# A selective-scan kernel: in-place split in PSUM, half-unit sum table, y addition on VectorE, zero matmuls

### Which function is being tuned?

```python
# 8 images of 64x64x96; D_INNER 192, D_STATE 16, DT_RANK 6, K = 4 scan directions
x_dbl = einsum('bkdl,kcd->bkcl', xs, x_proj_w)
dts, Bs, Cs = split(x_dbl, [6, 16, 16])
delta = softplus(einsum('bkrl,kdr->bkdl', dts, dt_proj_w) + dt_proj_b)
for l in range(4096):                       # for each direction k
    h = exp(delta[l] * A) * h + (delta[l] * u[l]) * B[l]
    y[l] = einsum('bkdn,bkn->bkd', h, C[l])
y = y + xs * D                              # then the four directions are added
...                                         # before: group norm, input projection, depthwise conv, SiLU
...                                         # after: norm, gate, output projection, attention, feed-forward
```

### What was edited?

The projection stays in PSUM: ScalarE makes the first bfloat16 part straight from PSUM, VectorE (no longer GpSimd) subtracts it in place in PSUM, and the later parts read PSUM. A table gives how many half units (512 columns) TensorE sums at each step, and the four matmuls of the next tile's projection stand at four different steps. The matmuls that put earlier y into PSUM and ScalarE's copies of y are removed; VectorE adds the sum to y, with the skip term in the first direction. At four steps of each tile, TensorE adds four zero matmuls (bfloat16, 512 columns) to the y bank. Preparation steps also move between positions in the tile.

```diff
-def summed_at(v):
-
-    if v < U0 // 2:
-        return v + 5
-    if v < U0:
-        return v + 4
-    return v + 5 if v < U0 + U1 // 2 else v + 4
-
+def halves_in(v):
+
+    if v % U in (4, 20):
+        return 0
+    if v % U in (15, 23):
+        return 4
+    return 3 if v % 2 else 1
+
+
+SUM_FROM = 5
+SUM_STEPS = U
...
-            def project(m, tile):
-
-                if tile.s == 0:
-
-                    pe.wait_ge(conv_act, m * PER["conv_act"] + 16)
-                    pe.wait_ge(in_copied, m * PER["in_copied"] + 16)
-                else:
-                    pe.wait_ge(delta_ready, m * PER["delta_ready"] + tile.s * 2)
-                for q in range(2):
-                    pe.matmul(bank(MB + q), wx0[:, tile.k, :], tile_of(xa, slice(0, P), tile.k, tile.pos, q, 2),
-                              start=True, stop=False)
-                    mm = pe.matmul(bank(MB + q), wx1[:, tile.k, :],
-                                   tile_of(xb, slice(0, DH), tile.k, tile.pos, q, 2), start=False, stop=True)
-                mm.then_inc(proj_ready, 1)
+            def project(m, tile, pieces):
+
+                for piece in pieces:
+                    q = piece // 2
+                    if piece == 0 and tile.s == 0:
+                        pe.wait_ge(conv_act, m * PER["conv_act"] + 16)
+                        pe.wait_ge(in_copied, m * PER["in_copied"] + 16)
+                    elif piece == 0:
+                        pe.wait_ge(delta_ready, m * PER["delta_ready"] + tile.s * 2)
+                    if piece % 2 == 0:
+                        pe.matmul(bank(MB + q), wx0[:, tile.k, :],
+                                  tile_of(xa, slice(0, P), tile.k, tile.pos, q, 2), start=True, stop=False)
+                    else:
+                        mm = pe.matmul(bank(MB + q), wx1[:, tile.k, :],
+                                       tile_of(xb, slice(0, DH), tile.k, tile.pos, q, 2), start=False, stop=True)
+                    if piece == 3:
+                        mm.then_inc(proj_ready, 1)
...
-                def earlier_y(tile, half):
-
-                    rows = slice(0, DH) if half else slice(0, P)
-                    buf, w_ = ((xb if half else xa, dskip[rows, half, rows]) if tile.k == 0
-                               else (y1 if half else y0, ident[rows, rows]))
-                    for q in range(2):
-                        pe.matmul(ps[rows, YB + q, :], w_, tile_of(buf, rows, tile.k, tile.pos, q, 2),
-                                  start=True, stop=False)
-
-                def sum_y(tile, u, parts):
+                def sum_y(tile, u, q):
 
                     half = half_of(u)
-                    if u in (0, U0) and 0 in parts:
-                        if tile.s * 2 + half > 0:
-                            pe.wait_ge(y_taken, b * PER["y_taken"] + tile.s * 2 + half)
-                        pe.sem_inc(passed, 1)
-                        earlier_y(tile, half)
-                    pe.wait_ge(p_done, b * PER["p_done"] + tile.s * U + u + 1)
-                    for q in parts:
-                        p = cp[:, u % CR, q * T:(q + 1) * T]
-                        if half == 0:
-                            m = pe.matmul(bank(YB + q), ident[:, :], p, start=False, stop=(u == U0 - 1))
-                        else:
-                            m = pe.matmul(ps[0:DH, YB + q, :], fold[:, :], p, start=False, stop=(u == U - 1))
-                    if 1 in parts:
+                    if u in (0, U0) and q == 0 and tile.s * 2 + half > 0:
+                        pe.wait_ge(y_taken, b * PER["y_taken"] + tile.s * 2 + half)
+                    if q == 0:
+                        pe.wait_ge(p_done, b * PER["p_done"] + tile.s * U + u + 1)
+                    p = cp[:, u % CR, q * T:(q + 1) * T]
+                    if half == 0:
+                        m = pe.matmul(bank(YB + q), ident[:, :], p, start=(u == 0), stop=(u == U0 - 1))
+                    else:
+                        m = pe.matmul(ps[0:DH, YB + q, :], fold[:, :], p, start=(u == U0), stop=(u == U - 1))
+                    if q == 1:
                         m.then_inc(y_summed, 1)
 
-                def summed_in(v):
-
-                    due = [unit(v - lag) for lag in (5, 4)]
-                    return [(t, u) for t, u in due if t is not None and summed_at(u) - u == v - t.s * U - u]
+                def add_zeros(half, count):
+
+                    n = DH if half else P
+                    for _ in range(count):
+                        pe.matmul(ps[0:n, YB, :], zerob[:, 0:n], sel_b[:, 0:4, :].rearrange("p u n -> p (u n)"),
+                                  start=False, stop=False)
+
+                summed = [0]
...
-                    if v % 2:
-                        for tn_, un in summed_in(v - 1)[-1:]:
-                            sum_y(tn_, un, (1,))
-                        for tn_, un in summed_in(v):
-                            sum_y(tn_, un, (0, 1))
-                    else:
-                        for tn_, un in summed_in(v)[:-1]:
-                            sum_y(tn_, un, (0, 1))
-                        for tn_, un in summed_in(v)[-1:]:
-                            sum_y(tn_, un, (0,))
+                    if v >= SUM_FROM:
+                        for n in range(summed[0], summed[0] + halves_in(v)):
+                            tn_, un = unit(n // 2)
+                            sum_y(tn_, un, n % 2)
+                        summed[0] += halves_in(v)
...
-                            if v == 4:
-                                project(b, nxt)
-                            if v == 12:
+                            if v in (1, 3, 4, 5):
+                                project(b, nxt, ((0, None, 1, 2, 3)[v - 1],))
+                            if v == 11:
                                 project_dt(b, nxt, 0)
-                            if v == 18:
+                            if v == 17:
                                 project_dt(b, nxt, 1)
+                        if v in (7, 9, 13):
+                            add_zeros(0, 4)
+                        if v == 21:
+                            add_zeros(1, 4)
...
-                act.copy(proj[0:96 + 4 * R, :], pair(MB, 96 + 4 * R)).then_inc(proj_copied, 1)
+                act.copy(proj[:, :], pair(MB, 2 * NS)).then_inc(proj_copied, 1)
                 if tile.s >= 2:
                     act.wait_ge(b_ready, m * PER["b_ready"] + (tile.s - 1) * NV)
-                act.wait_ge(proj_copied, m * PER["proj_copied"] + tile.s + 1)
-                act.copy(stack[:, tile.s % 2, :], proj[0:96 + NDT, :]).then_inc(hi_ready, 1)
+                act.copy(stack[0:96 + 4 * R, tile.s % 2, :], pair(MB, 96 + 4 * R)).then_inc(hi_ready, 1)
 
             def middle(m, tile):
                 act.wait_ge(rest_ready, m * PER["rest_ready"] + tile.s + 1)
-                act.copy(stack[0:32, tile.s % 2, :], rest[0:32, :]).then_inc(mid_ready, 1)
-                act.copy(stack[64:96 + 2 * R, tile.s % 2, :], rest[64:96 + 2 * R, :]).then_inc(mid_ready, 1)
+                act.copy(stack[0:32, tile.s % 2, :], pair(MB, 32)).then_inc(mid_ready, 1)
+                act.copy(stack[64:96 + 2 * R, tile.s % 2, :],
+                         ps[64:96 + 2 * R, MB:MB + 2, :].rearrange("p a t -> p (a t)")).then_inc(mid_ready, 1)
...
-                def take_y(tile, half):
-
-                    act.wait_ge(y_summed, b * PER["y_summed"] + tile.s * U + (U if half else U0))
-                    if tile.s == 0:
-                        act.wait_ge(states_free, b * PER["states_free"] + 1)
-                    rows = slice(0, DH) if half else slice(0, P)
-                    act.copy(tile_of(y1 if half else y0, rows, tile.k, tile.pos),
-                             shaped(pair(YB, DH if half else P), tile.k)).then_inc(y_taken, 1)
...
-                    prv = tiles[tile.s - 1] if tile.s else None
                     for v in range(U):
-                        if v == 4 and prv is not None:
-                            take_y(prv, 1)
-                        if v == 20:
-                            take_y(tile, 0)
-                        decays(tile.s * U + v + 2)
                         if v % 2 == 0:
                             t, u = unit(tile.s * U + v - 2)
                             if t is not None:
                                 keep_states(t, u)
+                        if nxt is not None and v == 8:
+                            middle(b, nxt)
+                        decays(tile.s * U + v + 2)
                         if nxt is not None:
-                            if v == 6:
+                            if v == 7:
                                 take_projection(b, nxt)
-                            if v == 8:
-                                middle(b, nxt)
-                            if v == 14:
+                            if v == 13:
                                 softplus(b, nxt, 0)
                             if v == 19:
                                 softplus(b, nxt, 1)
```

(98 more changed lines are left out.)

### What did one profiled run look like?

One profiled execution on the slowest core, in us unless ns is written; L12 is line 12 of the kernel. 1 busy time (PEld: TensorE's weight loads), 2 busy tenths in 40 slices (PEclk: granted clock), 3 DMA queues, 4 the chain that ended last, 5 costly groups with the idle time before them and its releaser, 6 DMA issues.

```text
span 13560.5 us, 105836 instructions
## 1 busy us (share of the span) xinstructions
PE 11123.4 (82%) x26416; PEld 4046.0 (30%) x26416; DVE 11462.3 (85%) x7614; ACT 5595.9 (41%) x6947; POOL 10054.9 (74%) x4420
## 2 busy tenths in 40 slices
PE   6888888888788887888878888788887888878887
PEld 2222332223322233222332223322232222422223
DVE  7898788987889878898788987889878898788986
ACT  3444344443444434444344443444434444344443
POOL 4888558885588855888558885688846888478884
PEclk8888888888888888898888888889888898888887
DMA  3555436554355543565436653456534565345652
GB/s 108 179 179 175 133 104 180 179 177 125 108 178 180 177 123 111 177 183 174 120 117 183 178 179 109 126 178 186 174 101 136 177 181 176 96 145 178 181 176 84
DMA packets 587163, 2078.44 MB, mean 153 GB/s; under 512 B 86860, under 2 KB 87404, under 8 KB 583334
## 3 DMA queue, kind: packets, MB, share of 16 engines
q1 hardware_dynamic: 586502, 2071.12, 50.5%
HBM read 2041.42 MB, written 29.36 MB: 153 GB/s over the span
## 4 chain that ended last, share of the span: by engine, by line
PE 38%; DVE 28%; issue 26%; ACT 6%; DVEq 1%; POOL 1%; DMA 0%; SPq 0%; ACTq 0%; POOLq 0%
DVE work L1163 17%; PE ps L592 10%; DVE ps L1145 5%; PE ps L577 4%; PE ps L567 4%; PE ps L594 4%; ACT ps L858 3%; PE ps L534 3%; PE ps L532 3%; DVE ps L1105 2%; PE ps L677 1%; PE ps L676 1%; PE ps L548 1%; ACT y L877 1%; PE ps L661 1%
## 5 line engine op out<-in xcount | busy, mean ns | idle before, releaser
L1359 POOL TENSOR_TENSOR work<-work 128x1024 f32<-128x1024 f32 x3072 | 7268.4, 2386 | 1349.2 <-DVE work L1163 1320.6
L592 PE MATMUL ps<-work,ident 128*128 128x512 f32 x8192 | 4287.4, 658 | 0.0
L1163 DVE TENSOR_TENSOR_SCAN work<-work,carry,ps 128x1024 f32<-128x1024 f32 x1728 | 3975.2, 2328 | 2.8
L1145 DVE TENSOR_TENSOR ps<-both,ps 128x1024 f32<-128x1024 f32 x2304 | 2765.5, 1216 | 843.8 <-PE ps L567 826.7
L567 PE MATMUL ps<-stack,sel_b 96*128 96x512 bf16 x4608 | 1548.2, 421 | 1956.3 <-DVE work L1163 1922.0
L862 ACT ACTIVATE work<-both,a_neg 128x1024 f32<-128x1024 f32 x2304 | 2604.9, 1144 | 504.1 <-DVE work L1163 478.4
L858 ACT ACTIVATE ps<-both,a_neg 128x1024 f32<-128x1024 f32 x768 | 857.9, 1117 | 3772.6 <-DVE work L1163 3772.3
L592 PEld LDWEIGHTS ps<-work,ident 128*128 128x128 f32 x8192 | 1737.9, 213 | 1797.8 <-issue 1550.1
L594 PE MATMUL ps<-work,fold 128*64 128x512 f32 x4096 | 2044.2, 636 | 0.0
L1369 POOL TENSOR_TENSOR work<-both,work 128x1024 f32<-128x1024 f32 x768 | 1803.5, 2348 | 6.1 <-POOL both L1342 3.3
L1163 DVE TENSOR_TENSOR_SCAN work<-ps,carry,work 128x1024 f32<-128x1024 f32 x576 | 1353.0, 2349 | 176.1 <-ACT carry L869 120.0
(11 more groups left out here) (155 smaller groups left out, 8378.3 us busy)
## 6 DMA issues: line engine op xcount, KB each, us to landing
work<-bc SPq DMA_DIRECT2D x2560, 512.0 KB, 4.2
work<-bc SPq DMA_DIRECT2D x2560, 256.0 KB, 5.7
bc<-proj SPq DMA_DIRECT2D x128, 128.0 KB, 4.6
both<-in_x SPq DMA_DIRECT2D x8, 1536.0 KB, 9.6
work<-in_x SPq DMA_DIRECT2D x8, 1536.0 KB, 6.4
out<-y SPq DMA_DIRECT2D x8, 1536.0 KB, 5.1
y<-in_conv_w SPq DMA_DIRECT2D x1, 864.0 KB
sel_b<-in_sel_b SPq DMA_DIRECT2D x1, 576.0 KB
```

What stands on the lines that cost most here:

```text
L592: m = pe.matmul(bank(YB + q), ident[:, :], p, start=False, stop=(u == U0 - 1))
L1145: dve.tensor_tensor(x_, du[:, half_of(u), :], x_, ALU.mult).then_inc(mult_done, 1)
L1163: dve.tensor_tensor_scan(scan_order(h[:, u % HR, :], tile.k), scan_order(decay, tile.k), scan_order(new, tile.k), 0.0 if tile.first else c ...
L1359: pool.tensor_tensor(c_, h[:, u % HR, :], c_, ALU.mult).then_inc(p_done, 1)
```

### How fast was the old version?

| quantity | value |
|---|---|
| median of 3 runs | 13566.87 us (13514.03 to 13571.42) |
| profiled execution | 13562.66 us, span 13560.5 us |
| VectorE busy | 11462.3 us, 85% |
| TensorE busy (matmuls) | 11123.4 us, 82% |
| GpSimd busy | 10054.9 us, 74% |
| ScalarE busy | 5595.9 us, 41% |
| granted TensorE clock | 0.869 of full |
| chain that ended last | TensorE 38%, VectorE 28%, issue 26%, ScalarE 6% |

### What happened to the run time?

Change in run time: -2.6%.

The changed kernel takes 13211.24 us (median of 4 runs, 13167.86 to 13248.33) against 13569.15 us before (4 runs). The ratio is 0.9741, 95% interval 0.9700 to 0.9783. The profiled execution took 13210.56 us, with a span of 13208.8 us and a mean granted TensorE clock of 0.900 (0.869 before).

The account below looks back on a forecast made before the run. The prediction took VectorE to set the scan stage's pace; 13,567 us plus 330 of added VectorE work less 640 of waiting gave about 13,250. It predicted 13,240 us, range 12,980 to 13,510.

Parts of the forecast that it names:

- VectorE sets the pace, and waits behind bursts in TensorE's queue: Scan stage of 128 tiles: VectorE nearly always busy, its multiplications idle 826.7 us, 6.5 us a tile, for B's spread.
- A burst of six takes 4.40 or 2.77 us, at a lower and a higher clock: TensorE's queue ahead of a spread: six sum matmuls in a row, 4.40 us at one place, 2.77 at another.
- The removed earlier y is 4.75 us a tile of TensorE: TensorE in the scan stage: dropping the earlier y matmuls removes 608.1 us, or 4.75 us a tile.
- I count 5 of the 6.5 us a tile as gained: VectorE's waits for B's spread in the scan stage: shorter bursts gain 5 us a tile, about 640 us.
- Net 2.6 us a tile added to VectorE: Two y additions and a subtraction, 3.6 us, plus 0.5 for strides, less 1.5 on the last split part; about 330 us.
- The zeros may hold the clock up: Sixteen added bfloat16 matmuls a tile, 6.7 us, mostly where TensorE waits in the scan stage; may hold its clock up.
- The sum 13,567 + 330 - 640: Whole kernel: starting time plus VectorE's added work less the waits gained, about 13,250 us.
- GpSimd stays behind VectorE: Scan stage: GpSimd, relieved of its subtraction, stays behind VectorE; no size given.

### Why the prediction came out as it did

The main cause of the measured gain is VectorE's vanished wait for TensorE. The scan stage is paced by VectorE, whose multiplications waited 826.7 us for TensorE's spread of B before the change and 43.1 us after; the scan stages of eight images shrank by 534 us, from 11210.8 to 10676.8. The stages behind the scans gave 184 us back, because TensorE ran there at a lower granted clock, and 352 us remained between the two profiled executions.

- **"VectorE sets the pace, and waits behind bursts in TensorE's queue": held, and shown for most of the wait.** Before the change 3.8 of 6.5 us a tile were waited ahead of the multiplication for unit 8 and 1.8 ahead of the one for unit 21. With the projection at one step and the earlier number of sums at each step, 27.6 us of waiting came back in one image's scan stage; with earlier y put back on TensorE, 37.6 us; with both, 71.4 of the 101.8 us that the change had removed there. The two stood in the same burst, ahead of the spread for unit 8, and with both the idle time there was 3.85 us a tile again. With the second half of the delta matmuls one step later, some 17 us of idle time came back in that image, at another spread and at the y additions. Without the zeros no waiting to speak of came back (4.6 us against 3.3). Where the remainder came from was not tried.
- **"A burst of six takes 4.40 or 2.77 us, at a lower and a higher clock": held for the clock.** The granted clock in the two stretches was 0.60 and 1.00. But the row's six are records, two to a float32 matmul, so each is a burst of three half units. Between two spreads up to six half units stood before, and at most four do now.
- **"The removed earlier y is 4.75 us a tile of TensorE": too small.** The skip-term matmuls stand in rows of their own (85.1 and 60.7 us) beside the 608.1, which makes 5.9 us a tile. The sum did not use this term.
- **"I count 5 of the 6.5 us a tile as gained": too small.** VectorE's idle time ahead of the multiplications fell by 6.1 us a tile (843.8 to 58.7 us over 128 tiles). In the scan stage its idle time fell by 7.2 us a tile in all, from 8.5 to 1.35, since waits of the scans shrank too.
- **"Net 2.6 us a tile added to VectorE": too small.** Its busy time rose by 3.2 us a tile (11462.3 to 11876.8 us). The three added operations took 4.8 us a tile (613.4 us) where 4.1 was counted. The subtraction took 1,226 ns and the skip-term additions 1,250, as priced, but additions in the strided directions took about 2.34 us against 1.2: 1.15 us more for each of the two in half of the tiles, so 1.15 us a tile on average where the forecast had 0.5. The last split part fell from a mean of 2,279 ns to 1,228 over the whole span, a gain of 1.05 us where 1.5 was counted; the 2,845 ns it was counted from belonged to nine tiles.
- **"The zeros may hold the clock up": not where it was placed.** Without the zeros the scan stage kept its length (1335.0 against 1334.6 us an image), though its clock was lower (0.92 against 0.94). What moved were the stages behind it, 2508.0 us in sum without the zeros and 2358.6 with them. The zeros' own time was priced too high: 4.2 us a tile (533.7 us) and not 6.7, since four of them in a row took 1.03 us and not four times 421 ns.
- **The step that missed most is the sum's boundary.** The sum 13,567 + 330 - 640 changed the scan stage alone and left the rest at its old time. The scan stage gained 534 us and not 310, the following stages lost 184, and the two misses nearly cancel. That 13,240 us lies 0.2% from the measured 13,211 us is luck, and does not confirm the terms. With more zero matmuls in each image's last tile and after its last sum, the following stages were back at 2150.0 us and the kernel took 13003.0 us, a ratio of 0.9621, with the first seven of these stages at a clock of 0.80 to 0.81 again; so the 184 us hang on the clock.
- **"GpSimd stays behind VectorE": held.** Of the 1158.0 us that GpSimd sat idle ahead of its products after the change, 1150.6 us ended with a scan. It has come close: 22% of the chain that ended last runs through GpSimd now, against 1% before.

In the changed kernel the fall of the clock looks as follows. Windows of the third image (three stretches) and the fourth (two), around the end of the scans at 4822.3 and 6476.7 us; columns are bounds, length, busy time of PE, PEld, DVE, ACT and POOL, granted clock, DMA share, GB/s:

```profile
4771.30:4822.30 51.00, 40.30 (x109) 15.46 (x108) 50.40 (x28) 14.26 (x13) 44.73 (x20) 1.00 0.66 182
4822.30:4832.80 10.50, 8.10 (x19) 2.48 (x18) 2.33 (x2) 0.00 (x0) 2.53 (x2) 1.00 0.24 78
4832.80:4931.70 98.90, 98.13 (x119) 26.22 (x119) 36.84 (x54) 33.28 (x64) 0.00 (x0) 0.50 0.06 24
6427.00:6476.70 49.70, 38.45 (x97) 14.25 (x96) 49.10 (x27) 14.26 (x13) 43.54 (x19) 0.93 0.65 180
6476.70:6549.70 73.00, 68.41 (x165) 23.05 (x163) 40.92 (x60) 38.01 (x82) 2.50 (x2) 1.00 0.11 43
```

In the third image TensorE had run at full clock (2.4 GHz) for the last 51 us of the scans, and 10.5 us later it fell to the half level (1.2 GHz), just as the norm's matmuls had begun; it stayed there for 98.9 us, 98.1 of them busy. In the fourth image the clock had dipped shortly before the scans' end, and then stood at full for 73 us.

In both images TensorE idles 2.40 us ahead of the norm's first matmul, for the last y addition. Over the eight traced kernels, before and after among them, 28 of 64 following stages saw such a fall within 18 us of the scans' end, and each came at most 2.0 us after the end of this pause (2.40 us, or 1.95 us where ScalarE takes y). But 28 other stages had the same pause and kept the full clock there, all eight of the kernel before among them. In the remaining eight, those of the run with more zeros, twelve zeros fill the pause, and none fell. So the pause goes with every fall seen here, and does not decide alone. A thinner last tile does not decide it either. With earlier y put back on TensorE, TensorE was busy for 82.1 of the last 100 us of the third image's scans, against 80.9 before the change, and the clock fell all the same. The first three rows are that kernel, the last is the 100 us of the kernel before:

```profile
4695.80:4795.80 100.00, 82.08 (x193) 26.80 (x194) 97.56 (x55) 39.24 (x38) 94.11 (x41) 0.97 0.67 193
4795.80:4812.30 16.50, 14.55 (x36) 4.58 (x34) 0.00 (x0) 1.86 (x1) 2.48 (x2) 1.00 0.15 48
4812.30:4907.90 95.60, 94.83 (x108) 24.31 (x108) 35.10 (x52) 31.19 (x55) 0.00 (x0) 0.50 0.06 25
4855.80:4955.80 100.00, 80.88 (x171) 25.87 (x170) 95.10 (x54) 39.13 (x39) 91.67 (x40) 0.90 0.64 187
```

What else decides whether the clock falls stays open.

The Trainium skill, page "TensorE: Matmul & The Clock Gate", section "What's actually happening", says that the low clock is the default and that activity releases it. The run with more zeros agrees in its outcome (2150.0 us against 2358.6 for the following stages); the stretch of 98.9 us, in which a busy TensorE stayed at the half level, does not, and there the measurement decides. The same page, section "Seeing it yourself", warns that clock records in a trace can be unreliable, and that the gate has been seen stuck at a quarter for 50 us and more. Here the matmuls bear the half level out: one kind of the norm's matmuls took 1,141 ns in the mean in the third image after the change, and 645 ns in the third image before it.

### What carries over to other kernels?

When an in-order engine feeds the one that sets the pace, read how long the block ahead of each feeding instruction is: dealing out the block gained here although TensorE had idle time all along. Price an operation moved onto the pacing engine in its strided form too: y on VectorE cost 49.7 us of busy time an image and saved 37.6 us of waiting. And put the stage behind the changed one into the sum: a change in one stage can move the TensorE clock of the next, here by some 40 us a stage. How busy TensorE had been did not tell which arrangement keeps it up; zero matmuls in the last tile and in TensorE's pause behind it kept it up in all eight images.

### What did the runs show of the hardware that was not expected?

- VectorE's addition of a PSUM sum to SBUF data took 1,185 ns at its shortest and 2,373 at its longest for the same 1,024 elements. The skip-term additions, which are contiguous, took about 1,250 ns; the long ones belong to the two strided directions.
- The last split part, with two SBUF inputs, took 1,222 to 6,149 ns before (27 of 128 took 5,954 or more, the others at most 1,405); with one input in PSUM its mean was 1,228 ns. The Trainium skill, page "SBUF — State Buffer", section "SBUF: two separate sides", says that VectorE operations with two SBUF inputs and GpSimd operations that read SBUF lock each other out of a shared pair of ports; the trace agrees, as each of the 27 long ones lay across three GpSimd multiplications and ended about 1.1 us after the third, though no run isolated it.
- Following stages that compute the same took 275 to 283 us or 316 to 326 us over the first seven images of the profiled executions, at a granted clock of about 0.80 to 0.81 in the one case and 0.67 to 0.69 in the other.
